# A latent-attention block on 8 cores: the hand-over from cross-attention to the second LayerNorm, and the distances of the hyperbolic attention

## The diff under test

The last output projection no longer goes by way of x. During the last step x's rows are freed of their mean and laid, turned, into two PSUM banks (`lay_turned_rows`), w_o is freed of its row means, and the last projection is added to these banks already turned. The same sum untransposed goes to two other banks, from which mean and variance are taken. 1/std is applied when q, k and v are copied out of PSUM. In each head's 32 rows the key side now carries the inverse of its length factor (by sign, in four rows) and the query side likewise in a second copy (`qi_ext`), so one product per head of 32 contraction rows gives the distance in one 64-column part and the inverse in the other. Four such products work on the four 32-row parts of TensorE, each writing to its own PSUM bank. The v products move ahead of the distances; the copies of v go to ScalarE.

```diff
+            def lay_turned_rows():
+                pe.wait_ge(s_ya, STEPS - 1)
+                pe.wait_ge(s_hi, 2 * (STEPS * PAIRS - 1))
+                pe.wait_ge(s_cn, 2)
+                for c in range(NC):
+                    for t in range(NT):
+                        pe.matmul(ps[:, T_XT[c], t * P:(t + 1) * P], xn[:, t, c * P:(c + 1) * P], ident,
+                                  start=(t == 0), stop=False, skip_group_check=True)
+            def lay_rows():
+                for t in range(NT):
+                    pe.matmul(ps[:, T_XR[t], 0:D], ident, x_sb[:, t, :], start=True, stop=False,
+                              skip_group_check=True)
...
             last_step(STEPS - 1)
+            lay_turned_rows()
             for s in range(SLOTS - 4, SLOTS):
                 pv((STEPS - 1) * SLOTS + s)
-            keep_warm(5, T_K[0], split_weights)
-            turn_output(STEPS - 1, PV)
+            lay_rows()
+            turn_output(STEPS - 1, T_TURN)
             keep_warm(4, T_K[0], split_weights)
-            project_o(STEPS - 1, SIDE)
-            keep_warm(28, T_K[0], split_weights)
-            pe.wait_ge(s_ln, 2 * LN)
-            transposes(T_XN, P, NT).then_inc(s_xt, 1)
-            keep_warm(4, T_K[0], split_weights)
+            pe.wait_ge(s_te, STEPS)
+            pe.wait_ge(s_cn, 3)
+            for c in range(NC):
+                pe.matmul(ps[:, T_XT[c], 0:TQ], wo_mean_free[:, c * P:(c + 1) * P], o_turn[:, :],
+                          start=False, stop=True, skip_group_check=True).then_inc(s_xT, 1)
+            for t in range(NT):
+                pe.matmul(ps[:, T_XR[t], 0:D], o_turn[:, t * P:(t + 1) * P], wo_raw[:, 1, :],
+                          start=False, stop=True, skip_group_check=True).then_inc(s_xr, 1)
...
-            for h in range(SH):
-                mm = pe.matmul(ps[:, T_IQ[h // (SH // 2)], at:at + OWN], q_inv[:, h:h + 1].to_broadcast([OWN, P]),
-                               cst[0:OWN, C_CLAMP:C_CLAMP + OWN], start=True, stop=True)
...
-                for g in range(2):
-                    mm = pe.matmul(ps[:, T_DIST[b], g * 4 * OWN:(g + 1) * 4 * OWN], k_rows[:, t, first + g, :],
-                                   q_diag[:, first + g, :, :].rearrange("p j q -> p (j q)"), start=True, stop=True)
...
+            def distances(t):
+                pe.wait_ge(s_krow, t + 1)
+                for g in range(G):
+                    for j in range(4):
+                        rows = slice(SR * j, SR * (j + 1))
+                        to = ps[:, T_DIST[t][j], :].rearrange("p (x g q) -> p x g q", x=2, g=G)[:, :, g, :]
+                        mm = pe.matmul(to, k_rows[rows, t, g, :], q_rows[rows, g, :, :], start=(g == 0),
+                                       stop=(g == G - 1), skip_group_check=True)
+                        if g == G - 1 and j % 2:
+                            mm.then_inc(s_dist, 1)
...
+            turn_keys(0)
+            turn_queries(0, q_ext, cst[0:OWN, C_IDENT:C_IDENT + OWN])
+            turn_queries(1, qi_ext, cst[0:OWN, C_CLAMP:C_CLAMP + OWN])
+            keep_warm(4, T_DIST[0][0], split_weights)
+            distances(0)
+            turn_keys(1)
+            distances(1)
-            pe.wait_ge(s_pos, 4)
-            keep_warm(80, T_DIST[0], split_weights)
+            pe.wait_ge(s_rat, 1)
+            keep_warm(80, T_DIST[0][0], split_weights)
...
+            def free_of_mean(t):        # ScalarE, in the last step
+                act.wait_ge(s_cs, 3)
+                copy(xn[:, t, :], x_sb[:, t, :], ACT.Identity, bias=centre[:, t:t + 1]).then_inc(s_cn, 1)
...
+                    if last and q in CENTRE_IN:          # (6, 7)
+                        free_of_mean(CENTRE_IN.index(q))
                     if q == PERIODS - 1 and n + 1 < STEPS:
                         take_rows(n + 1, SIDE)
                     high_parts(n, 2 * q + 1)
...
+            positive(0)
+            key_rows(1)
+            positive(1)
+            roots(0)
+            positive(2)
+            roots(1)
+            positive(3)
             roots(2)
             roots(3)
...
-            def clamped(b):             # VectorE
-                link(tt(inv[:, b, :].rearrange("p (h q) -> p h q", h=SH // 2),
-                        ps[:, T_IQ[half], :].rearrange("p (h q) -> p h q", h=SH // 2),
-                        k_inv[:, t, heads].unsqueeze(2).to_broadcast([P, SH // 2, OWN]), ALU.mult), s_inv, 2 * b + 1)
-                link(stt(inv[:, b, :], inv[:, b, :], 0.0, inv[:, b, :], ALU.is_lt, ALU.max), s_inv, 2 * b + 2)
             def ratios(b):
                 dve.wait_ge(s_pos, b + 1)
-                stt(ratio[:, b, :], inv[:, b, :], 1.0, ratio[:, b, :], ALU.min, ALU.mult).then_inc(s_rat, 1)
+                values = ratio[:, b, :].rearrange("p (k n) -> p k n", k=2)
+                stt(values, distances_of(b, 1), 1.0, values, ALU.min, ALU.mult).then_inc(s_rat, 1)
```

More of the change, by code:

```diff
@@ L66 @@
 EXPERTS_IN = (6, 3)
-T_XN, T_Q, T_K, T_QT, T_KT, T_IQ, T_V, T_O = (5, 6), 2, (0, 1), 4, (3, 7), (5, 6), 3, 7
-T_DIST = (0, 1, 2, 4)
+T_TURN, T_XT, T_XR, T_Q, T_K, T_V, T_QT, T_KT, T_O = 0, (7, 1), (5, 3), 2, (4, 6), 0, (7, 5), (1, 6), 7
+T_DIST = ((2, 3, 4, 5), (0, 1, 6, 7))
+SUMS_IN, CENTRE_IN = 5, (6, 7)
 T_OT, T_Y, T_XT2, T_X2T, T_GATE, T_MASK, T_BEST, T_HID, T_SUM = 5, 6, (2, 3), 0, 4, 5, 6, 1, 7
@@ L79 @@
 C_RANK = C_ONE + 1
-CONSTS = C_RANK + E
+C_SIGNS = C_RANK + E
+CONSTS = C_SIGNS + 16
+HUGE, FULL = 1e30, 3e38
 def constants(np):
@@ L89, in constants @@
     c[:, C_RANK:C_RANK + E] = E - np.arange(E)
+    c[:, C_SIGNS:C_SIGNS + 16] = (1, -1, HUGE, -HUGE, FULL, FULL, 1, 1, 1, -1, -HUGE, HUGE, FULL, FULL, 2 / CLAMP, 2 / CLAMP)
     return c
@@ L153, in perceiver @@
         newton = sb("newton", [P, NT])
+        square = sb("square", [P, NT])
+        centre = sb("centre", [P, NT + 1])
         scratch = sb("scratch", [P, 8])
@@ L191, in perceiver @@
         hid, x2T, out_T = [p32[:, i:i + 128].rearrange("p (c t) -> p c t", c=NC) for i in (1024, 1152, 1280)]
-        vx = h32[:, 0:NT * SH * (SD + 1)].rearrange("p (t h d) -> p t h d", t=NT, h=SH)
+        vx = h32[:, 0:NT * SH * (SD + 1)].rearrange("p (t j g d) -> p t j g d", t=NT, j=4, g=G)
         k_inv = h32[:, 544:576].rearrange("p (t h) -> p t h", t=NT)
+        k_signed = h32[:, 1584:1712].rearrange("p (t h r) -> p t h r", t=NT, h=SH)
+        q_signed = h32[0:OWN, 1712:1776].rearrange("p (h r) -> p h r", h=SH)
         k_zero, k_len = [h32[:, i:i + 32].rearrange("p (t h) -> p t h", t=NT) for i in (576, 608)]
@@ L202, in perceiver @@
         q_zero, q_len, q_inv = [h32[0:OWN, 1520 + SH * i:1520 + SH * (i + 1)] for i in range(3)]
-        q_diag = l32[:, 0:1024].rearrange("p (g j q) -> p g j q", g=G, j=4)
+        qi_ext = l32[0:OWN, 0:512].rearrange("p (h r) -> p h r", h=SH)
+        q_rows = l32[:, 512:1024].rearrange("p (g x q) -> p g x q", g=G, x=2)
+        wo_mean_free = wo_raw[:, STEPS % 2, :]
         xm, hm = [l32[:, i:i + 1024].bitcast(FP16).rearrange("p (i c e t) -> p i c e t", i=2, c=NC, e=E)
@@ L268, in perceiver @@
         s_out = sem("s_out")
+        s_cs = sem("s_cs")
+        s_cn = sem("s_cn")
+        s_xT = sem("s_xT")
+        s_xr = sem("s_xr")
+        s_x1 = sem("s_x1")
+        s_rl = sem("s_rl")
+        s_kx1 = sem("s_kx1")
         s_pq = sem("s_pq")
@@ L283, in perceiver @@
         s_ki = sem("s_ki")
-        s_iq = sem("s_iq")
         s_inv = sem("s_inv")
@@ L368, in low_done, with distances_of @@
                 eng.wait_ge(s_lc, j + 1 - sum(i < j for i in LOW_BY_POOL))
+        def distances_of(b, part):
+            first = T_DIST[b // 2][b % 2 * 2]
+            return ps[:, first:first + 2, part * G * OWN:(part + 1) * G * OWN]
         block = stack.enter_context(nc.Block())
@@ L654, in last_step @@
                     pv_before(n, q)
+            def lay_turned_rows():
[7 more added lines that the diff above has]
+            def lay_rows():
+                pe.wait_ge(s_vl, STEPS * KCH - 1)
+                pe.wait_ge(s_hi, 2 * STEPS * PAIRS)
+                for t in range(NT):
+                    pe.matmul(ps[:, T_XR[t], 0:D], ident, x_sb[:, t, :], start=True, stop=False,
+                              skip_group_check=True)
             pe.wait_ge(s_mz, 3)
@@ L710, in _ @@
                 mm.then_inc(s_pk, 1)
[L712 to L721, removed]
-            for h in range(SH):
-                at = h % (SH // 2) * OWN
-                mm = pe.matmul(ps[:, T_IQ[h // (SH // 2)], at:at + OWN], q_inv[:, h:h + 1].to_broadcast([OWN, P]),
-                               cst[0:OWN, C_CLAMP:C_CLAMP + OWN], start=True, stop=True)
[L726 to L739, removed]
-                for g in range(2):
-                    mm = pe.matmul(ps[:, T_DIST[b], g * 4 * OWN:(g + 1) * 4 * OWN], k_rows[:, t, first + g, :],
-                                   q_diag[:, first + g, :, :].rearrange("p j q -> p (j q)"), start=True, stop=True)
-                mm.then_inc(s_dist, 1)
```

(178 more changed lines are left out.)

1 line of the change is left out of this document (added).

## What the kernel has to compute

```python
x = x + xattn(layernorm(x), ctx)        # 16 heads of 64, 4096 keys, softmax, then @ w_o
x = x + attn(layernorm(x))              # 16 heads of 16, hyperbolic distance
x = x + ffn(layernorm(x))               # 8 experts, top 1

def layernorm(x): return (x - mean(x)) / sqrt(var(x) + 1e-5)

# attn, for each head
q, k, v = x @ wq.T, x @ wk.T, x @ wv.T
diff_sq = |q|^2 + |k|^2 - 2 q.k
denom   = max((1 - |q|^2) * (1 - |k|^2), 1e-6)
cosh    = max(1 + 2 * diff_sq / denom, 1)
out     = softmax(-arccosh(cosh)) @ v;   out @ wo.T
```

## Where the time went without the edit

| what | value |
|---|---|
| median of 3 runs | 509.92 us (509.32 to 511.05) |
| the profiled execution | 510.7 us, span of the slowest core 508.9 us (the others 505.5 to 507.8) |
| TensorE busy, share of the span | 96% |
| VectorE, ScalarE, GpSimd | 75%, 75%, 60% |
| last exponential of the cross-attention (ScalarE, line 908) ends | 445.82 us |
| last low half (GpSimd, line 1367) ends | 447.34 us |
| last product of the cross-attention begins | 448.45 us |
| last heads' output turned (line 554, x2) | 449.21 us, 0.44 us long |
| 128x256 ScalarE or VectorE operation | 0.38 or 0.42 us |
| 128x512 ScalarE: clip (line 1011), roots (lines 1006, 1007) | 0.59, 0.62 and 0.71 us |
| 128x512 VectorE operation | 0.69 us |
| matmul halves in fp32 at 256 columns (line 703), mean | 392 ns busy, 4 in 1.08 us |
| small products, lines 724 and 758, in the chain | 32 each, 3.57 and 3.64 us |
| q, k products (lines 703, 708) in the chain | 1.08 and 1.92 us, ending at 459.44 us |
| v products (line 746) in the chain | 1.73 us, from 469.69 us |

### Its profile

How to read it: one execution, slowest core, us unless ns; L and a number is a source line. 1 busy time by engine, 2 the same in 40 slices (tenths; PEclk the granted TensorE clock), 3 DMA queues, 4 the chain that set the end, 5 groups by cost and what they waited for, 6 DMA issues and landing times.

```text
span 508.9 us, 17552 instructions; the slowest of 8 cores (505.5 to 508.9 us)
## 1 busy us (share of the span) xinstructions
PE 486.1 (96%) x7559; PEld 362.6 (71%) x7559; DVE 382.5 (75%) x540; ACT 379.4 (75%) x506; POOL 306.3 (60%) x269
## 2 busy tenths in 40 slices
PE   2989999999999999999999999999999999989987
PEld 1336777777777777777777777777777778868956
DVE  4797887787778877878787778877888768857342
ACT  3767878887878787878888788778877788825930
POOL 1615776776777667776776677766776778630000
PEclk9999999999999999999999999999999999998959
DMA  7866001000100010001000000000000000000000
GB/s 219 275 188 228 3 3 33 3 3 12 33 1 3 14 34 1 3 14 32 3 3 12 14 3 1 13 3 2 3 8 8 3 3 3 3 1 2 2 0 8
DMA packets 6127, 15.21 MB, mean 30 GB/s; under 512 B 914, under 2 KB 3490, under 8 KB 5794
## 3 DMA queue, kind: packets, MB, share of 16 engines
q1 hardware_dynamic: 6050, 14.09, 8.9%
HBM read 14.02 MB, written 0.07 MB: 28 GB/s over the span
## 4 chain that ended last, share of the span: by engine, by line
PE 87%; DVE 7%; ACT 2%; issue 2%; DMA 1%; POOL 0%; SPq 0%; ACTq 0%; DVEq 0%
PE ps L504 16%; PE ps L460 16%; PE ps L449 15%; PE ps L471 6%; PE ps L523 6%; PE ps L527 5%; PE ps L525 5%; PE ps L542 3%; PE ps L486 3%; DVE m_part L1113 3%; PE ps L561 1%; DMA cst<-in_const 1%; PE ps L809 1%; DVE m_part L1110 1%; PE ps L741 1%
## 5 line engine op out<-in xcount | busy, mean ns | idle before, releaser
L1367 POOL TENSOR_TENSOR p_lo<-p_raw,p_hi 128x512 f16<-128x512 f32 x247 | 291.3, 1201 | 128.0 <-ACT p_hi L908 128.0
L894 ACT ACTIVATE p_raw<-ps 128x1024 f32<-128x1024 f32 x128 | 131.7, 1029 | 31.2 <-PE ps L504 22.2
L908 ACT ACTIVATE p_hi<-ps 128x1024 f16<-128x1024 f32 x128 | 131.1, 1025 | 0.0
L1113 DVE TENSOR_REDUCE m_part<-ps 128x2 f32<-128x1024 f32 x72 | 87.0, 1223 | 32.6 <-PE ps L471 31.8
L523 PE MATMUL ps<-v_sb,p_hi 128*128 128x65 f16 x1024 | 105.8, 193 | 0.6 <-POOL p_lo L1367 0.5
L525 PE MATMUL ps<-v_sb,p_hi 128*128 128x64 f16 x1024 | 105.4, 192 | 0.0
L527 PE MATMUL ps<-v_sb,p_lo 128*128 128x65 f16 x1024 | 105.1, 194 | 0.0
L523 PEld LDWEIGHTS ps<-v_sb,p_hi 128*128 128x128 f16 x1024 | 93.7, 98 | 15.6 <-issue 14.3
L525 PEld LDWEIGHTS ps<-v_sb,p_hi 128*128 128x128 f16 x1024 | 94.3, 97 | 1.0
L527 PEld LDWEIGHTS ps<-v_sb,p_lo 128*128 128x128 f16 x1024 | 94.4, 97 | 0.0
L460 PE MATMUL ps<-wv_hi,ctx_hi 128*128 128x128 f16 x512 | 89.0, 219 | 0.0
(11 more groups left out here) (185 smaller groups left out, 861.8 us busy)
## 6 DMA issues: line engine op xcount, KB each, us to landing
stage<-in_ctx SPq DMA_DIRECT2D x8, 512.0 KB, 10.8
stage<-in_w SPq DMA_DIRECT2D x2, 2048.0 KB, 13.4
wqk_raw<-in_wqk SPq DMA_DIRECT2D x8, 256.0 KB, 4.3
wv_raw<-in_wv SPq DMA_DIRECT2D x8, 128.0 KB, 2.9
wo_raw<-in_wo SPq DMA_DIRECT2D x8, 128.0 KB, 2.1
aqk_T<-in_aqk SPq DMA_DIRECT2D x1, 512.0 KB, 14.3
avo_T<-in_avo SPq DMA_DIRECT2D x1, 512.0 KB, 15.4
x_sb<-in_x SPq DMA_DIRECT2D x1, 256.0 KB, 3.6
```

What stands on the lines that cost most here:

```text
L894: copy(p_raw[:, s:s + 2, :, :].rearrange("p k h q -> p h k q"), ps[:, first:first + 2, :].rearrange("p h (k q) -> p h k q", k=2), ACT.Exp, ...
L908: copy(p_hi[:, s:s + 2, :, :].rearrange("p k h q -> p h k q"), ps[:, first:first + 2, :].rearrange("p h (k q) -> p h k q", k=2), ACT.Exp, ...
L1113: nc.vector.tensor_reduce(m_part[:, j, t, :], ps[:, bank:bank + 2, :], AX.X, ALU.max) \
L1367: nc.gpsimd.tensor_tensor(p_lo[:, s % NP, :, :].rearrange("p h q -> p (h q)"), p_raw[:, s % NX, :, :].rearrange("p h q -> p (h q)"), p_hi[ ...
```

## Forecast, written ahead of the run

The prediction took latency of dependent operations to bound the tail, then ScalarE alone from the first clip. Ln table 3.6 us earlier, less 0.4 us of clock loss, gave 3.2 us less: 506.7 us, range 504.3 to 510.2.

## On the chip

Faster: a run takes 0.68% less time than it did.

The changed kernel took 506.66 us (median of 10 executions), the kernel before 510.29 us in the executions timed beside it; the ratio is 0.9932, with a 95% interval of 0.9914 to 0.9949. The profiled execution took 505.41 us, with spans of 500.8 to 503.6 us over the eight cores (before: 505.5 to 508.9). The medians include executions in which the cores of a die ran at a lower clock; the ratios leave those out, so the ratios are what to compare.

The account below looks back on a forecast made before the run.

Parts of the forecast that it names:

- Turned x earlier by 4.7 us: Tail after o_turn's copy: only two projections and a copy remain, some 1.6 us, so 4.7 us gained.
- Start of the tail 1.2 us later: Last step: mean-free copy 0.4 us, fp32 laying of x 0.4 us, turned laying perhaps 0.4 us delay the tail.
- 1/std about when k's first product ends: Tail: statistics move beside the q, k and v products, so part of the gain lasts.
- Distances of a tile in about 1 us: Distance stage: about 1 us per tile if four 32-row parts overlap in fp32 as line 504's two 64-row parts do.
- first clip at zero near 462 us: Start of ScalarE's distance clips: near 462 us instead of 467.14 us, with k and q rows ready near 461.0 us.
- ScalarE bound by 8.8 us of clips, roots and copies: First clip to Ln table: ScalarE alone bounds, 8.8 us against 7.3 us before; table loads about 470.9 us, 3.6 us earlier.
- Clock loss of 0.4 us: After the Ln table: idle matmuls end before weights are ready; clock at 0.50 costs up to 2 us, 0.4 us taken.
- the distances beside the hand-over: Tail: overlapping distance products let the first clip begin near 462 us, after k and q rows near 461.0 us.
- The strongest way to the other side: Distances: non-overlapping fp32 weight loads take 3.6 us twice; with a fallen clock, kernel 512 us; chance of slower 0.11.

## Looking back

### Why the kernel became faster, and where the forecast was off

The kernel before took 510.29 us, the changed one 506.66 us. The main cause is the hand-over. Before, the last heads' projection was added to x, the rows went through the whole LayerNorm and were turned again: 6.69 us from the turned output to the turned x. Now the projection lands turned on rows laid there ahead of time: 1.98 us. With the new hand-over alone, and the old distances, the kernel reached a ratio of 0.9943 to the kernel before, of the 0.9932 of the whole change; with the new distances alone it was 0.9990 (0.9978 to 1.0003), no difference that can be told.

The forecast was 506.7 us, faster. The direction and the main mechanism were right; that the time agrees this closely is luck, because terms of the sum were mis-sized by more than the difference and partly offset each other. Step by step:

- Turned x earlier by 4.7 us, with two projections and a copy left. Measured: 4.71 us (6.69 against 1.98 us).
- Start of the tail 1.2 us later, for work moved into the last step. This term was mis-sized; measured: 0.42 us (41.54 to 41.96 us from the last step's first exponential to the copy of the turned output). Only the mean-free copy in ScalarE's last period lies on the path: the one a period earlier was made up by a shorter wait. The turned laying of x ran while TensorE waited for GpSimd's last low half, and the 0.94 us of fp32 laying cost hardly anything: from the last high-part exponential to the copy of the turned output it was 4.92 us before and 4.94 us after.
- 1/std about when k's first product ends. Measured: it is ready at 454.18 us, and k's product releases ScalarE at 454.43 us. The statistics are off the path.
- Distances of a tile in about 1 us, if four row parts overlap in fp32, first clip at zero near 462 us. Measured: 1.12 us, and 461.46 us. With the same products ordered one row part after another a tile took 2.75 us at full clock and up to 5.1 us at the lower one, and the kernel was 0.6% slower than before the change. The Trainium skill, page "TensorEngine Tiling (Array Packing)", Key Properties, says that tiles work independently, weight loads and matmuls both, and its table under Theoretical Speedup has up to 4 for a dimension of 32. The traces agree with an overlap, at a factor of 2.5 (2.75 against 1.12 us).
- ScalarE bound by 8.8 us of clips, roots and copies from the first clip to the Ln table. This term was mis-sized: it took 7.18 us. By recorded durations the clips, roots and the key copy alone sum to 8.3 us, but in the chain they follow each other at 0.49 to 0.61 us, closer than their recorded 0.59 to 0.73 us; and v's copies were done while TensorE still worked on the first tile. The kernel before showed this pitch already: the operations below start 0.52 and 0.61 us apart. On the slowest core the Ln table loads 5.84 us earlier instead of 3.6 us.

```profile
469.36 0.62 ACT L1006 ACTIVATE ctx_hi<-ctx_hi 128x512 f32<-128x512 f32 x1
469.88 0.71 ACT L1007 ACTIVATE ctx_lo<-ctx_hi,cst 128x512 f32<-128x512 f32 x1
470.49 0.59 ACT L1011 ACTIVATE ctx_hi<-ps 128x512 f32<-128x512 f32 x1
```

- Clock loss of 0.4 us behind it. This term was mis-sized the other way. The idle matmuls end 1.3 us before the weights are ready, the clock falls from 2.4 to 1.2 GHz within the weighted sums, and they take 4.08 to 5.07 us on the eight cores instead of 3.64 to 3.75 us; from the Ln table to the end the cores take 33.9 us in the mean instead of 32.8 us, 1.1 us more. With 94 idle matmuls in place of 80 the sums took 3.55 to 3.98 us and that part 33.0 us.

The forecast also put the distances beside the hand-over as a source of gain. Dropping the 16 products that spread q's inverse over the partitions, and the block-diagonal copy of q, looks large on TensorE, 8.1 us of chain (4.53 and 3.57 us) against 2.3 us (1.12 and 1.17 us). But from the copy of the turned output to the load of the Ln table it takes only 0.52 us at full clock with the old hand-over (23.56 to 23.04 us) and 1.17 us with the new one (19.99 to 18.82 us). New work came with it: the lengths' inverses are laid out by sign, the queries are turned twice, v's products moved ahead of the turning of the keys, and the second tile's key rows are copied between ScalarE's clips. What the new form gives beyond that is the clock: in the old distances it fell on six of eight cores, which cost about 1.2 us there, and in the new ones on none.

The strongest way to the other side, fp32 weight loads that do not overlap, did not come about in the kernel as written. The reordered products show that a missing overlap is real: the order of two loops decides between faster and slower than before. Part of that loss was the lower clock and the 80 idle matmuls, which at that clock outlasted the wait for the weights by 1.8 to 3.0 us. Whether the row part or the PSUM bank, which change together, makes the overlap was not tested.

Left open: the profiled pair of executions differs by 5.3 us, the medians by 3.6 us. The changed kernel's nine executions that its ratio counts lie between 505.31 and 509.05 us, each set by its slowest core, with mean granted clocks of the cores from 0.98 to 0.993. In them the mean of the eight spans is 502.6 us and the slowest core's 504.8 us; in 14 such executions of the kernel before, from a later session, it is 507.0 and 508.7 us. The mean core thus gains about 4.4 us, as in the traces, and the slowest less, 3.9 us, because the cores lie further apart. That the slowest core is one whose clock fell more often in the tail fits, but those executions have no trace.

### What to carry to other kernels

Where a normalisation stands between two products in a latency-bound tail, the mean can be taken out of rows and weights ahead of time and 1/std applied to the product's output; the statistics then run beside the products. When such a path is shortened, the idle matmuls laid for the old waits have to be counted anew: here they ended 1.3 us too early and the clock took back about 1 us. Products on 32-row parts should be issued so that neighbours go to different parts, each with its own PSUM bank as here. And a chain of operations is better sized by the distance of their starts in the trace than by their recorded durations.

### What was not expected of the hardware

- TensorE's granted clock fell while the engine worked without a gap. Before the change it stood at 0.80 in a stretch in which TensorE was busy for 5.80 of 5.80 us and which began within the products that spread q's inverse (fp32, 64 rows, 64 columns); on two of the eight cores it stayed at 1.00 through the same products. In the serial products on one 32-row part at a time it was 0.50 over 5.00 of 5.00 us. With neighbouring products on different parts, 1.1 us a tile, it stayed at 1.00 through the same place on all eight cores. Which property of these products matters was not tested.
- Between cores of one execution the same program differs in where the clock falls: with the new hand-over and the old distances, the way from the copy of the turned output to the Ln table took 19.99 us on one core and 22.85 us on another, while with the new distances all eight lay between 18.82 and 18.84 us.
- ScalarE's chained 128x512 operations take 0.49 to 0.61 us each in the chain of waits though each is recorded with 0.59 to 0.73 us; sums of recorded durations overstate such a chain (8.3 us by the durations of the kernel before for the clips, the roots and one copy, 7.18 us measured).
